# Query and key pieces stored once and repeated by the loads, in a two-layer attention and expert kernel

**Profiler page.** How to read it: one execution, slowest core, us unless ns; L and a number is a source line. 1 busy time by engine, 2 the same in 40 slices (tenths; PEclk the granted TensorE clock), 3 DMA queues, 4 the chain that set the end, 5 groups by cost and what they waited for, 6 DMA issues and landing times. The chain is left out here.

```text
span 2692.9 us, 46242 instructions
## 1 busy us (share of the span) xinstructions
PE 2051.3 (76%) x16904; PEld 970.0 (36%) x16904; DVE 2009.4 (75%) x3432; ACT 1503.6 (56%) x2914; POOL 548.8 (20%) x676
## 2 busy tenths in 40 slices
PE   6889873774438999999999539999999998259920
PEld 5668652763212222222222212222222222259920
DVE  6677666565558999999896658989999994475636
ACT  4443431142123988989889215988989898105510
POOL 2223210465611000000000120000000000006655
PEclk9889885697666999999999767999999999559965
DMA  4000000134341011011000340001000100202312
GB/s 180 0 0 0 0 15 24 42 86 84 96 141 35 22 35 34 20 39 31 22 22 11 102 145 15 29 24 35 29 29 30 33 12 10 106 10 64 68 49 55
DMA packets 93241, 120.14 MB, mean 45 GB/s; under 512 B 22896, under 2 KB 55792, under 8 KB 92784
## 3 DMA queue, kind: packets, MB, share of 16 engines
q1 hardware_dynamic: 84080, 99.11, 11.6%
q0 software_dynamic: 8960, 18.37, 3.1%
HBM read 69.18 MB, written 42.73 MB: 42 GB/s over the span
## 5 line engine op out<-in xcount | busy, mean ns | idle before, releaser
L1252 DVE TENSOR_REDUCE mx<-psum 128x1 f32<-128x1024 f32 x1024 | 1175.5, 1216 | 91.2 <-PE psum L1140 91.1
L1229 ACT ACTIVATE p<-psum 128x512 f32<-128x512 f32 x2048 | 1102.6, 596 | 130.0 <-PE psum L1162 95.1
L1140 PE MATMUL psum<-ks,qs 64*128 64x512 bf16 x2048 | 638.2, 395 | 103.8 <-PEq L84 70.5
L1174 PE MATMUL psum<-p,v_ext 128*32 128x256 f32 x8192 | 659.1, 394 | 42.3 <-ACT p L1229 42.1
L1162 PE MATMUL psum<-qs,ks 64*128 64x512 bf16 x2048 | 632.7, 385 | 2.1 <-ACT p L1229 1.5
L1174 PEld LDWEIGHTS psum<-p,v_ext 128*32 128x32 f32 x8192 | 162.3, 108 | 480.6 <-ACT p L1229 257.2
L1162 PEld LDWEIGHTS psum<-qs,ks 64*128 64x128 bf16 x2048 | 122.8, 94 | 406.9 <-ACT p L1229 370.6
L604 ACT ACTIVATE hid<-psum,stage 128x128 f32<-128x128 f32 x448 | 132.4, 367 | 207.4 <-issue 101.6
L1046 POOL CAST m_near<-mx 128x16 bf16<-128x16 f32 x128 | 25.3, 198 | 1046.3 <-DVE mx L1252 1042.2
L548 POOL DMA_INDIRECT x_in<-n_rows,token_of x152 | 168.4, 1108 | 273.5 <-POOLq L84 183.3
L1140 PEld LDWEIGHTS psum<-ks,qs 64*128 64x128 bf16 x2048 | 118.7, 94 | 161.6 <-DVE mx L1252 80.9
(11 more groups left out here) (192 smaller groups left out, 2098.3 us busy)
## 6 DMA issues: line engine op xcount, KB each, us to landing
qs<-qk_parts SPq DMA_DIRECT2D x128, 102.0 KB
ks<-qk_parts SPq DMA_DIRECT2D x128, 102.0 KB
qk_parts<-piece__1 SPq DMA_DIRECT2D x48, 256.0 KB
qk_parts<-piece__2 SPq DMA_DIRECT2D x48, 256.0 KB
answers<-y_out SPq DMA_DIRECT2D x152, 64.0 KB
ew<-in_moe SPq DMA_DIRECT2D x1, 5136.0 KB, 18.8
ew<-in_moe SPq DMA_DIRECT2D x1, 4624.0 KB, 14.7
n_rows<-xn SPq DMA_DIRECT2D x8, 512.0 KB, 3.2
```

Of the source, the lines that this page charges most:

```text
L1140: pe.matmul(psum[:, bank, :], a["qs"][r, g % NKF, j % KM, i * P:(i + 1) * P], a["ks"][r, g % NKF, j % KM, k * HALF:(k + 1) * HALF], start= ...
L1174: last = pe.matmul(psum[GR * j:GR * j + VW, O_BANK, q], t["v_ext"][:, b * NT + i, VE * (h0 + j):VE * (h0 + j) + VW], a["p"][:, (GH * s + j ...
L1229: act.activation(a["p"][:, n % NP, :], psum[:, S_BANK + n % NS, :], ACT.Exp, scale=DH ** -0.5)\
L1252: dve.tensor_reduce(a["mx"][:, g % 2, h, j, 0, c:c + 1], psum[:, bank:bank + 2, :].rearrange("p a c -> p (a c)"), AX.X, ALU.max)\
```

**Timings so far.**

| what | value |
|---|---|
| median of 3 runs | 2693.84 us (2687.4 to 2694.51) |
| the profiled execution | 2694.74 us, span 2692.9 us |
| TensorE busy | 2051.3 us (76%) |
| VectorE busy | 2009.4 us (75%) |
| ScalarE busy | 1503.6 us (56%) |
| row maxima (VectorE, 1024 of them) | 1175.5 us, 1216 ns each |
| issues of stores of pieces | 96 of 256 KB |
| issues of loads of groups | 256 of 102 KB |
| issues of moves of sums | 512 (16 KB and 2 KB) |

**Reference program.**

```python
def _L1_attn_ref(x, Wq, bq, Wk, bk, Wv, bv, Wo, bo):      # HEADS = 16, D = 8 features a head
    q = _rope(proj(Wq, bq))
    k = _rope(proj(Wk, bk))
    v = proj(Wv, bv)
    scores = jnp.einsum('bhtd,bhsd->bhts', q, k) / scale
    attn = jax.nn.softmax(scores, axis=-1)
    out = jnp.einsum('bhts,bhsd->bhtd', attn, v)
    ...
# the last layer does the same in its attention:
        q = q * cos + _rotate_half(q) * sin
        k = k * cos + _rotate_half(k) * sin
        scores = jnp.einsum("bhqd,bhkd->bhqk", q, k) / sqrt(HD)
        attn = jax.nn.softmax(scores, axis=-1)
        ao = jnp.einsum("bhqk,bhkd->bhqd", attn, v)
```

**Modification.** The pieces are stored to HBM once, without repetition, and each of a group's four heads is loaded by seven transfers instead of two: three for the query rows (one piece repeated three, two and one times), three for the key rows (the first three, two and one pieces), one that zeroes the query rows of the maxima from a stored blank row. The products stand in another order accordingly. The keys' constant rows come from the memset. In the second layer the third piece is computed on GpSimd instead of VectorE. The four denominators of a half go out by one transfer, ahead of the four numerators. Maxima are turned four steps ahead instead of three, and run 26 units ahead of the scores instead of 24.

```diff
-TERMS = ((0, 0), (0, 1), (1, 0), (1, 1), (0, 2), (2, 0))
+TERMS = ((0, 0), (0, 1), (0, 2), (1, 0), (1, 1), (2, 0))
+LOADS = GH * (2 * PIECES + 1)
 def load_group(sp, t, layer, a, g):
     if g % NG == 0:
         for k in range(2):
             wait_for_pair(sp, t, layer, 2 * b + k)
+    done = t["group_loaded"][n]
     for j in range(GH):
-        r = slice(KT * (j // KM), KT * (j // KM) + ROWS_QK)
-        sp.dma_start(a["qs"][r, n, j % KM, :], t["parts"][b, 0, h0 + j, :, :]).then_inc(t["group_loaded"][n], 16)
-        sp.dma_start(a["ks"][r, n, j % KM, :], t["parts"][b, 1, h0 + j, :, :]).then_inc(t["group_loaded"][n], 16)
+        row = KT * (j // KM)
+        for i in range(PIECES):
+            many = PIECES - i
+            sp.dma_start(a["qs"][row:row + many * DH, n, j % KM, :], t["parts"][b, 0, h0 + j, i, :, :]
+                         .unsqueeze(1).to_broadcast([DH, many, L])).then_inc(done, 16)
+            sp.dma_start(a["ks"][row:row + many * DH, n, j % KM, :], t["parts"][b, 1, h0 + j, 0:many, :, :]
+                         .rearrange("m c l -> c m l")).then_inc(done, 16)
+            row += many * DH
+        sp.dma_start(a["qs"][row:row + PIECES, n, j % KM, :], t["blank"].to_broadcast([PIECES, L])).then_inc(done, 16)
...
@@ attention_inputs, SyncE
             if layer == 0:
-                sp.wait_ge(row_set, 2)
-                for b in range(B):
-                    for k in range(2):
-                        sp.dma_start(t["parts"][b, k, :, len(TERMS) * DH:, :],
-                                     a["pieces"][k][0:HEADS, 0:1, :].to_broadcast([HEADS, PIECES, L]))\
-                            .then_inc(rows_stored, 16)
+                sp.wait_ge(cleared, 1)
+                sp.dma_start(t["blank"], a["qs"][0:1, 0, 0, :]).then_inc(blank_stored, 16)
             for b in range(B):
                 for k in range(2):
                     pair = 2 * b + k
-                    for i, term in sorted(enumerate(TERMS), key=lambda e: e[1][k]):
-                        sp.wait_ge((piece0, piece1, piece2)[term[k]], NH * (pair + 1))
-                        sp.dma_start(t["parts"][b, k, :, i * DH:(i + 1) * DH, :],
-                                     a["pieces"][term[k]][:, pair % PAIRS, :]).then_inc(t["pair_stored"][pair % PAIRS], 16)
+                    for i, made in enumerate((piece0, piece1, piece2)):
+                        sp.wait_ge(made, NH * (pair + 1))
+                        sp.dma_start(t["parts"][b, k, :, i, :, :], a["pieces"][i][:, pair % PAIRS, :])\
+                            .then_inc(t["pair_stored"][pair % PAIRS], 16)
...
@@ attention_inputs, VectorE (layer 0 now alone) and GpSimd (layer 1)
-                    if n >= LATE:
-                        last_piece(n - LATE)
+                    if layer == 0 and n >= LATE:
+                        last_piece(dve, n - LATE)
...
-                dve.memset(a["ks"][:, :, :, :], 0.0).then_inc(cleared, 1)
+                dve.memset(a["ks"][:, :, :, :], -1.0).then_inc(cleared, 1)
...
+                    if layer and n >= LATE:
+                        last_piece(pool, n - LATE)
...
@@ attention
-LEAD = 24
+LEAD = 26
+MOVES = GH + 1
...
-                plan[STEPS * g + NT * h - 3].append(("turn_max", g, h, 0))
+                plan[STEPS * g + NT * h - 4].append(("turn_max", g, h, 0))
...
@@ move_out
+                c = slice(h * HALF, (h + 1) * HALF)
+                r = slice(DH * GH * g0, DH * GH * (g0 + 1))
+                sp.dma_start(a["den"][r, h, :], a["o_raw"][DH:P:GR, h, :].rearrange("j (a c) -> j a c", a=DH))\
+                    .then_inc(moved[h], 16)
                 for j in range(GH):
                     r = DH * (GH * g0 + j)
-                    sp.dma_start(a["num"][r:r + DH, h * HALF:(h + 1) * HALF],
-                                 a["o_raw"][GR * j:GR * j + DH, h, :]).then_inc(moved[h], 16)
-                    sp.dma_start(a["den"][r:r + DH, h, :], a["o_raw"][GR * j + DH:GR * j + DH + 1, h, :]
-                                 .rearrange("p (a c) -> p a c", a=DH)).then_inc(moved[h], 16)
+                    sp.dma_start(a["num"][r:r + DH, c], a["o_raw"][GR * j:GR * j + DH, h, :]).then_inc(moved[h], 16)
```

More of the change, by code:

```diff
@@ L753, in wait_for_pair @@
     uses = len(range(pair % PAIRS, 2 * B, PAIRS))
-    eng.wait_ge(t["pair_stored"][pair % PAIRS], 16 * len(TERMS) * (layer * uses + pair // PAIRS + 1))
+    eng.wait_ge(t["pair_stored"][pair % PAIRS], 16 * PIECES * (layer * uses + pair // PAIRS + 1))
 def load_group(sp, t, layer, a, g):
@@ L762, in load_group @@
             wait_for_pair(sp, t, layer, 2 * b + k)
+    done = t["group_loaded"][n]
     for j in range(GH):
-        r = slice(KT * (j // KM), KT * (j // KM) + ROWS_QK)
-        sp.dma_start(a["qs"][r, n, j % KM, :], t["parts"][b, 0, h0 + j, :, :]).then_inc(t["group_loaded"][n], 16)
-        sp.dma_start(a["ks"][r, n, j % KM, :], t["parts"][b, 1, h0 + j, :, :]).then_inc(t["group_loaded"][n], 16)
+        row = KT * (j // KM)
[7 more added lines that the diff above has]
+        sp.dma_start(a["qs"][row:row + PIECES, n, j % KM, :], t["blank"].to_broadcast([PIECES, L])).then_inc(done, 16)
 def wait_for_group(eng, t, layer, g):
-    eng.wait_ge(t["group_loaded"][g % NKF], 16 * 2 * GH * (GROUPS // NKF * layer + g // NKF + 1))
+    eng.wait_ge(t["group_loaded"][g % NKF], 16 * LOADS * (GROUPS // NKF * layer + g // NKF + 1))
 def attention_inputs(nc, t, w, layer, a):
@@ L781, in attention_inputs @@
     T_BANK, V_BANK = 6, 4
-    with stage(nc, "loaded", "row_set", "rows_stored", "mixed", "step", "var_ready", "std_ready", "tile_ready", "turned",
+    with stage(nc, "loaded", "blank_stored", "mixed", "step", "var_ready", "std_ready", "tile_ready", "turned",
                "y_copied", "proj_done", "rot_a", "rot_used", "summed", "piece0", "rest", "piece1", "piece2", "v_done", "v_used", "cleared") as \
-            (block, loaded, row_set, rows_stored, mixed, step, var_ready, std_ready, tile_ready, turned,
+            (block, loaded, blank_stored, mixed, step, var_ready, std_ready, tile_ready, turned,
              y_copied, proj_done, rot_a, rot_used, summed, piece0, rest, piece1, piece2, v_done, v_used, cleared):
@@ L807, in _ @@
                         sp.wait_ge(cleared, 2)
+                        sp.wait_ge(blank_stored, 16)
                     for g in range(3):
@@ L851, in _, with last_piece @@
                 values(b)
+        def last_piece(eng, n):
+            b, k, h = jobs[n]
+            c, pair = slice(h * HALF, (h + 1) * HALF), 2 * b + k
+            eng.wait_ge(piece1, n + 1)
+            eng.tensor_tensor(a["pieces"][2][:, pair % PAIRS, c], a["rest"][:, n % RESTS, :],
+                              a["pieces"][1][:, pair % PAIRS, c], ALU.subtract).then_inc(piece2, 1)
         @block.vector
@@ L861, in norm @@
                 norm_steps(dve, t, link, (var_ready, std_ready, tile_ready), b, a["x"][b](), a["norm"][b]())
[L863 to L868, removed]
             def rotate(b):
@@ L900, in _ @@
             if layer == 0:
-                dve.memset(a["pieces"][0][0:HEADS, 0, :], 0.0).then_inc(row_set, 1)
-                dve.memset(a["pieces"][1][0:HEADS, 0, :], -1.0).then_inc(row_set, 1)
                 dve.memset(t["v_ext"][:, :, :], 1.0)
                 dve.memset(a["qs"][:, :, :, :], 0.0).then_inc(cleared, 1)
-                dve.memset(a["ks"][:, :, :, :], 0.0).then_inc(cleared, 1)
+                dve.memset(a["ks"][:, :, :, :], -1.0).then_inc(cleared, 1)
             norm(0)
             dve.wait_ge(loaded, 32)
-            if layer == 0:
-                dve.wait_ge(rows_stored, 16 * 2 * B)
             for b in range(B):
@@ L913, in _ @@
                 rotate(b)
-            for n in range(len(jobs) - LATE, len(jobs)):
-                last_piece(n)
+            if layer == 0:
+                for n in range(len(jobs) - LATE, len(jobs)):
+                    last_piece(dve, n)
         @block.gpsimd
@@ L936, in _ @@
                 take_rest(b)
+            if layer:
+                for n in range(len(jobs) - LATE, len(jobs)):
+                    last_piece(pool, n)
         @block.scalar
@@ L1052, in normalise @@
                 c = slice(h * HALF, (h + 1) * HALF)
-                pool.wait_ge(moved[h], 16 * 2 * GH * NG * (b + 1))
+                pool.wait_ge(moved[h], 16 * MOVES * NG * (b + 1))
                 pool.wait_ge(spread[h], 16 * (b + 1))
@@ L1217, in copy_out @@
                 if g:
-                    act.wait_ge(moved[h], 16 * 2 * GH * g)
+                    act.wait_ge(moved[h], 16 * MOVES * g)
                 act.activation(a["o_raw"][:, h, :], psum[:, O_BANK, :], ACT.Copy).then_inc(out_copied, 1)
@@ L1239, in _ @@
                 if kind == "recip":
-                    dve.wait_ge(moved[u], 16 * 2 * GH * NG * (g + 1))
+                    dve.wait_ge(moved[u], 16 * MOVES * NG * (g + 1))
                     if g:
@@ L1289, in build @@
         t["ident"] = sb("ident", [P, P])
```

(3 more changed lines are left out.)

**Predicted.** The prediction took SyncE's queue order to bound the first input stage, with no stall in attention. It summed 8 us there and 5 in the second layer to about 13 us, giving 2706 us, range 2680 to 2745.

**After the run.** Slower: a run takes 2.7% more time than it did.

The kernel after takes 2764.12 us (median; 2760.81 to 2767.45) against 2692.68 us before: ratio 1.0267, 95% interval 1.0256 to 1.0279, that is 71 us slower. Both are medians of eight runs; the 2693.84 us above is that of the first three.

The account below looks back on a forecast made before the run.

Parts of the forecast that it names:

- forecast +8: First input stage: longer loads add 13.7 us, 5.6 is given back, so the stage ends some 8 us later.
- the chain from the first late store to the first maximum: First input stage: three stores a pair instead of six shorten the 23.6 us behind the loads to an estimated 18.
- +5: Second layer's input stage: third piece goes to GpSimd, loads start an estimated 3 us earlier, net cost 5 us.
- 0.48 us: SyncE's queue: estimated time per load issue, making 84 loads take 40 us instead of 26.6.
- So no stall: Attention: store 3.02, 28 loads 13.4, five moves 3.5 make 19.9 us against 19.5; extra lead covers the 0.4.
- the extra step of lead: Attention: covers the 0.4 us by which SyncE's 19.9 us exceeds the 19.5 between two stores of maxima.
- the 13.4 of the forecast: Attention: estimated time of 28 loads on SyncE's queue, between two stores of maxima.
- The longer lead: Attention: costs about 2 us a layer; three moves fewer at the end of a layer give 2 back.
- the tail beyond the range: At 0.70 us for each issue, attention would stall as well and the time would pass 2750 us.

**Why the prediction was wrong.**

The main cause of the 71 us is the issue time of the loads on SyncE's queue, which issues one transfer after another, and what stands behind them there. With stores and loads put back alone the kernel took 2677 us, 87 us less. With the same loads, half of each group's moved ahead of the second store of maxima, it took 2695 us: 69 of the 87 us are the place of 16 us of issues in one stretch of the queue in attention. The rest, about 18 us, fell in the two input stages.

Point by point:

- That SyncE's queue bounds the input stage, and that the loads there grow, was right in mechanism and, in the first layer, in size: forecast +8, measured +7.5 us. The size is in part luck, as errors cancelled: the 84 loads took 48.1 us, not 40, while the chain from the first late store to the first maximum fell from 23.6 to 11.9 us, not to 18, and the loads began 2.4 us earlier, which the forecast had for the second layer alone. There it said +5, and +13.7 was measured: the loads were to start 3 us earlier because VectorE gave its third piece to GpSimd, but started 54.4 us after the layer's beginning against 53.3 before. With all but the stores and loads changed that stretch took 107.0 us, against 103.4 with the lead and the turn alone, so the other parts, the piece on GpSimd among them, cost 3.6 us here and gained nothing. With the new loads and the piece left on VectorE the stretch took 113.5 us, against 117.0.
- One issue was estimated at 0.48 us, between a load into an empty queue (0.32) and a copy of eight rows (0.70). With the gaps it took 0.573 on average: 0.65 to 0.73 for loads of 24 and 16 rows, 0.27 to 0.46 mostly for the small ones. With the same key rows as plain rows of HBM the issue of a key load of 24 or 16 rows fell from 0.65 to 0.45 and 0.41 us and the kernel by 58.5 us, with as many transfers and bytes.
- "So no stall": in attention one store, 28 loads and five moves were to take 19.9 us against 19.5 between two stores, with the extra step of lead for the rest. This is the step that failed, in two parts.

  The first is the size of an issue: the loads took 16.2 us and not 13.4, and the three make 22.7 us. That alone costs little: a group without the end of a batch takes 39.8 us in place of 38.98.

  The second is that only the store of maxima was counted as waiting behind the loads. The moves of the sums wait there too, and at six ends of a batch the reciprocal on VectorE needs them. At the first end they are issued 19.0 us after the last store of maxima, against 9.5 us with the old loads. The reciprocal waited 4.4 to 5.2 us, the turned maxima are copied behind it on the same engine, and so their store and the next scores came late as well. TensorE stood meanwhile, and its granted clock then was 0.50 in place of 1.00 for 3.4 to 6.8 us at each end. Of the 9 us lost at the first end, an estimated 2.5 us are the lower clock: three turns of TensorE's loop took 5.8 us there, at 1.00 each takes 1.11 us.

  In the first layer, by the times at which the turned maxima are copied, the four halves from each of three ends of a batch took 268 us together, against 240 with the loads split: 28 of the 33 us that attention lost in that layer against that kernel.
- The second of these is shown by itself where the key loads are plain rows: there 28 loads took 13.6 us, about the 13.4 of the forecast, and store, loads and moves 20.0 us. The halves within a batch then took 19.45 us, without a stall, as forecast, but the reciprocal still waited 2.1 to 3.7 us at the six ends, and attention lost 27 us in the two layers. So a right size of the issue would not have saved the step.
- The longer lead was to cost 2 us a layer, and fewer moves to give 2 back. That was wrong in sign: the lead and the turn alone made the kernel 15 us faster (2676 us, ratio 0.9945). Before, the maxima were stored just in time, so that the scores' weight loads waited for them 59 times for up to 0.6 us, and at the ends of a batch not in time. A row of the wait for the reciprocal, 1.25 us at the first end, stood in the profile before and was not read.
- At 0.70 us an issue attention was to stall and the time to pass 2750 us. This was named as the tail beyond the range; it happened at 0.573.

By parts, from the profiles: loads in attention +69, loads in the input stages +17, other parts of the second input stage +4, lead and turn -17 in the two attention stages; together +68, as the spans differ by 68.3 us, if the -5 that is then left in attention is put down to the fewer moves, which no run changed alone.

On the page "Perfetto Trace Analysis" the Trainium skill says, under What "DMA-bound" means, that a kernel may be bound by the issuing engine's sequencer, whose track is then solid with DMA slices that are descriptor generation and not movement of data. The trace agrees as far as it goes: in the loaded half SyncE issues for 22.7 us with no pause over 0.4 us, while the 16 DMA engines are busy for a share of 0.16 there (0.10 over attention without its ends, against 0.09 before). That these slices are descriptor generation no run here shows.

**What to carry to other kernels.**

Before splitting one transfer into several on a queue that also carries latency-bound work, list every consumer behind it in the queue, not only the one with the tightest period: here the moves for a reciprocal once a batch cost more than the stores of every half. The time of an issue can depend on the order of the rows it reads, so look for an order in which a load is plain rows: that gave 58.5 us here. Spread long bursts of issues over the schedule: in attention the same transfers cost 69 us in one stretch and nothing in two. A change with several parts is worth reading part by part: here two lines of the schedule were a gain of 15 us by themselves and, with the fewer moves and the piece on GpSimd, hid 130 of the 217 us that the new loads cost without them.

**What was not expected of the hardware.**

- SyncE's time for one issue goes in this kernel by the form of the pattern and hardly by the bytes: 0.65 us for 24 as for 16 rows of 2 KB in a pattern of three dimensions, 0.41 to 0.45 for 24 or 16 plain rows behind such loads, 0.29 for the 8 key rows, 0.27 for 3. Whether the number of dimensions or the order of the rows in HBM makes the difference was not separated, and why 24 or 16 plain rows do not come down to 0.29 stays open.
- What was issued just before seems to count as well: the 8 query rows took 0.46 us right behind a load of three dimensions, but 0.28 and 0.30 in two places after a pause of 0.4 us. The loads of 51 plain rows of the kernel before took about 0.30 at best, but in the input stages, where 24 follow each other, 0.9 to 2.2 us from the ninth on. So 0.30 is no price of such a load in a long burst.
- At the ends of a batch TensorE's granted clock was 0.50 for 3.4 to 6.8 us, beginning in waits of about 4 us; with the loads split, without the waits, it stayed at 1.00 there.
- The third piece (128x512, fp32 and bf16 to bf16) takes 1.41 us on GpSimd, against 0.72 on VectorE (means in the second input stage).
